# Cross projection in half-precision parts, maximum split on GpSimd, and the causal mask as 32x64 tiles

**Profiler page.** One profiled execution on the slowest core, in us unless ns is written; L12 is line 12 of the kernel. 1 busy time (PEld: TensorE's weight loads), 2 busy tenths in 40 slices (PEclk: granted clock), 3 DMA queues, 4 the chain that ended last, 5 costly groups with the idle time before them and its releaser, 6 DMA issues.

```text
span 750.7 us, 42808 instructions
## 1 busy us (share of the span) xinstructions
PE 674.7 (90%) x17986; PEld 554.8 (74%) x17986; DVE 661.8 (88%) x1652; ACT 564.7 (75%) x1350; POOL 461.1 (61%) x794
## 2 busy tenths in 40 slices
PE   0469999999999999999999999999999999999773
PEld 0247788888888887778878888788888788887662
DVE  6357999999999999999999999999999999999742
ACT  1357888888888887888888888888888888888531
POOL 7333666667666666567666666666666676666432
PEclk9979999999999999999999999999999999999865
DMA  6233222222222222222222222222222222222100
GB/s 194 61 71 85 37 39 41 39 43 43 41 39 41 44 43 39 39 42 45 40 39 41 45 43 42 37 41 46 41 38 42 43 45 40 37 43 42 30 19 12
DMA packets 167760, 34.34 MB, mean 46 GB/s; under 512 B 142096, under 2 KB 167056, under 8 KB 167568
## 3 DMA queue, kind: packets, MB, share of 16 engines
q1 hardware_dynamic: 166560, 29.80, 20.0%
q10 hardware_dynamic: 1008, 1.80, 0.7%
HBM read 10.58 MB, written 4.19 MB: 20 GB/s over the span
## 4 chain that ended last, share of the span: by engine, by line
DVE 62%; PE 18%; issue 10%; DVEq 3%; POOL 0%; ACT 0%; POOLq 0%
PE psum L802 15%; DVE self_neg_max L728 10%; DVE cross_neg_max L728 10%; DVE self_inv_sum L739 7%; DVE cross_neg_max L734 5%; DVE cross_inv_sum L739 5%; DVE ffn_hidden L765 3%; DVE rot_a L708 3%; DVE rot_b L711 3%; DVEq L603 3%; DVE moments L610 2%; DVE self_neg_max L734 2%; DVE ffn_gated L757 2%; DVE cross_qk L721 2%; PE psum L856 2%
## 5 line engine op out<-in xcount | busy, mean ns | idle before, releaser
L382 POOL TENSOR_TENSOR rot<-rot_a,rot_b 128x256 f32<-128x256 f32 x64 | 46.6, 729 | 114.9 <-DVE rot_b L711 114.9
L429 POOL TENSOR_TENSOR ffn_hidden<-ffn_hidden 128x384 f16<-128x384 f32 x64 | 59.0, 922 | 73.0 <-ACT ffn_hidden L551 73.0
L535 ACT ACTIVATE cross_stacked<-psum 128x1024 f16<-128x1024 f16 x64 | 65.5, 1024 | 22.0 <-PE psum L856 22.0
L728 DVE TENSOR_REDUCE cross_neg_max<-psum 128x16 f32<-128x1024 f32 x64 | 78.4, 1224 | 1.2 <-PE psum L802 0.5
L728 DVE TENSOR_REDUCE self_neg_max<-psum 128x16 f32<-128x1024 f32 x64 | 78.2, 1222 | 0.6 <-PE psum L802 0.4
L527 ACT ACTIVATE cross_probs<-psum 128x1024 f32<-128x1024 f32 x64 | 65.6, 1025 | 10.4 <-PE psum L802 3.4
L535 ACT ACTIVATE self_stacked<-psum 128x1024 f16<-128x1024 f16 x64 | 65.5, 1024 | 7.3 <-PE psum L856 3.5
L739 DVE RECIPROCAL cross_inv_sum<-psum 128x128 f32<-128x128 f32 x64 | 60.5, 945 | 7.6 <-PE psum L802 7.6
L739 DVE RECIPROCAL self_inv_sum<-psum 128x128 f32<-128x128 f32 x64 | 60.5, 945 | 6.1 <-PE psum L802 6.1
L527 ACT ACTIVATE self_probs<-psum 128x1024 f32<-128x1024 f32 x64 | 65.2, 1018 | 0.7 <-PE psum L802 0.6
L372 POOL TENSOR_TENSOR rstd<-var_eps,minus_half 128x3 f32<-128x3 f32 x70 | 61.4, 877 | 5.5
(11 more groups left out here) (129 smaller groups left out, 2025.0 us busy)
## 6 DMA issues: line engine op xcount, KB each, us to landing
self_key_diag<-self_stacked SPq DMA_DIRECT2D x256, 32.0 KB, 2.4
cross_key_diag<-cross_stacked SPq DMA_DIRECT2D x256, 32.0 KB
context<-in_ctx SPq DMA_DIRECT2D x64, 64.0 KB
out_x<-x_all SPq DMA_DIRECT2D x64, 64.0 KB, 1.8
x_all<-in_x SPq DMA_DIRECT2D x3, 896.0 KB, 6.1
x_all<-in_x SPq DMA_DIRECT2D x1, 832.0 KB, 11.9
w_int<-in_w_int ACTq DMA_DIRECT2D x1, 576.0 KB, 7.8
pick<-in_c_pick ACTq DMA_DIRECT2D x1, 512.0 KB, 7.8
```

Source lines behind the costliest of these rows:

```text
L382: pool.tensor_tensor(rot[:].rearrange("p a h d -> p (a h d)"), rot_a[:].rearrange("p a b -> p (a b)"), rot_b[:].rearrange("p a b -> p (a b ...
L429: pool.tensor_tensor(F.hidden16[:, 1], F.hidden[:], F.hidden16[:, 0], ALU.subtract).then_inc(F.hidden_low, 1)
L535: act.activation(s.stacked[:, p.u].rearrange("p a n -> p (a n)"), s.lin.bitcast(F16), ACT.Copy).then_inc(s.stacked_ready, 1)
L728: dve.tensor_reduce(s.neg_max[:], s.scores.rearrange("p b (h k) -> p (b h) k", k=SEQ), AX.X, ALU.max, negate=True).then_inc(s.max_ready, 1)
```

**Timings so far.**

| what | before |
|---|---|
| median of 3 runs (lowest to highest) | 749.15 us (747.34 to 751.4) |
| the profiled execution: its time, its span | 752.5 us, 750.7 us |
| busy share of the span: PE, DVE, ACT, POOL | 90%, 88%, 75%, 61% |
| chain that ended last, shares of the span | DVE 62%, PE 18%, issue 10%, DVEq 3% |
| granted PE clock, mean over the span | 0.968 |
| start of the self maximum in the chain, three steps | 401.66, 412.50, 422.83 us |
| PE busy in the float32 cross projection, whole run | 54.8 us in 256 matmul records |
| PE starts around 404 us: turn of the cross inputs, next stage | 404.01, 404.26 us |

**Computes.**

```python
def reference(x, ctx, ...):
    # causal self-attention, rotated q and k, a decay per head added to the scores
    x = x + self_attention(_layernorm(x), Wqkv, Wo, log_xi, pi_gate, e_gate)
    # cross attention: queries from x, keys and values from ctx (64 tokens a sequence)
    q = _layernorm(x) @ W_q.T + b_q;  k = ctx @ W_k.T + b_k;  v = ctx @ W_v.T + b_v
    x = x + softmax(heads(q) @ heads(k).T / sqrt(8)) @ heads(v) @ W_o.T + b_o
    # gated feed-forward, int32 weights / 127, hidden 384
    h = silu(_layernorm(x) @ wg.T) * (_layernorm(x) @ wu.T)
    return x + h @ wd.T
```

**Patch.** Four things. The cross weights and both cross inputs are split into float16 high and low parts (weights once on DVE, inputs for each pair on POOL), turned as four float16 blocks, and projected by three products with the scale taken out afterwards. `split_max` moves from DVE to POOL. The causal mask is added by eight matmuls of 32 rows each in place of two of 64 rows. The high half of every input split is written by a `tensor_scalar` in place of a `tensor_tensor` with a tile of ones, and the engines' lists are put in another order, some stages with another lag. (The new constants and buffers are left out below.)

```diff
@@ sync @@
                 load_context(at(2))
+                spread_keys(B, at(4))
                 spread_keys(A, at(1))
-                spread_keys(B, at(3))
@@ gpsimd @@
+            def split_max(s, p):
+                pool.wait_ge(s.max_ready, index(p, 1))
+                halves = s.neg_max[:].bitcast(BF16).rearrange("p (h a) -> p h a", a=2)
+                pool.tensor_tensor(halves[:, :, 0], s.neg_max[:], halves[:, :, 1], ALU.subtract).then_inc(s.max_split, 1)
...
-                pool.tensor_tensor(split[n][:, 0], source, one[:].broadcast_to([128, D]), ALU.mult).then_inc(split_high[n], 1)
+                pool.tensor_scalar(split[n][:, 0], source, 1.0, 0.0, ALU.mult, ALU.add).then_inc(split_high[n], 1)
                 pool.wait_ge(split_high[n], index(p, 1))
                 pool.tensor_tensor(split[n][:, 1], source, split[n][:, 0], ALU.subtract).then_inc(split_done[n], 1)
...
+            def split_cross(p):
+                pool.wait_ge(normed_ready[1], index(p, 1))
+                split_input(2, normed[1][:], B.inputs_turned, p)
...
+            def split_context(p):
+                pool.wait_ge(context_loaded[p.u], half_count(p, 16))
+                split_input(3, context[:, p.u, :], B.inputs_turned, p)
...
+                normalize_ffn(at(7))
+                split_self(at(1))
+                add_out_bias(at(5))
+                split_context(at(3))
+                split_max(B, at(5))
+                hidden_low(at(8))
+                split_ffn(at(7))
+                cross_low(at(4))
                 add_rotation(at(1))
                 inverse_deviation(at(0))
                 split_low(at(1))
-                normalize_ffn(at(6))
-                split_ffn(at(6))
-                split_self(at(0))
-                hidden_low(at(7))
-                cross_low(at(3))
-                add_out_bias(at(3))
+                split_max(A, at(2))
+                split_cross(at(3))
@@ scalar @@
-                act.activation(B.inputsT[:].rearrange("p n t -> p (n t)"), B.lin[:, 0:2 * TOK], ACT.Copy).then_inc(B.inputsT_ready, 1)
+                act.activation(B.inputsT[:].rearrange("p n t -> p (n t)"), B.lin[:, 0:2 * TOK].bitcast(F16), ACT.Copy).then_inc(B.inputsT_ready, 1)
@@ vector @@
-                dve.tensor_tensor(cross_qk[:].rearrange("p a h d -> p (a h d)"), B.lin[:, 0:2 * D], biases[:, 0:2].rearrange("p a d -> p (a d)"), ALU.add).then_inc(cross_qk_ready, 1)
+                dve.scalar_tensor_tensor(cross_qk[:].rearrange("p a h d -> p (a h d)"), B.lin[:, 0:2 * D], 1 / W_SCALE,
+                                         biases[:, 0:2].rearrange("p a d -> p (a d)"), ALU.mult, ALU.add).then_inc(cross_qk_ready, 1)
...
-            def split_max(s, p):
-                dve.wait_ge(s.max_ready, index(p, 1))
-                halves = s.neg_max[:].bitcast(BF16).rearrange("p (h a) -> p h a", a=2)
-                dve.tensor_tensor(halves[:, :, 0], s.neg_max[:], halves[:, :, 1], ALU.subtract).then_inc(s.max_split, 1)
...
-                maximum(A, at(3))
-                split_max(A, at(3))
-                normalize_cross(at(4))
-                invert(B, at(6))
-                scale_mixed(B, at(6))
-                normalize_self(at(1))
-                ffn_gated(at(8))
                 add_residual(B, at(6))
                 ffn_hidden(at(8))
+                maximum(B, at(5))
                 add_qk_bias(at(4))
-                maximum(B, at(5))
-                split_max(B, at(5))
                 invert(A, at(3))
-                ffn_residual(at(8))
                 scale_mixed(A, at(3))
                 rotate(at(1))
                 add_residual(A, at(3))
                 all_moments_after_first(at(0))
+                ffn_residual(at(8))
+                maximum(A, at(2))
+                normalize_cross(at(3))
+                invert(B, at(5))
+                scale_mixed(B, at(5))
+                normalize_self(at(0))
+                ffn_gated(at(7))
@@ tensor @@
-                pe.transpose(B.lin[:, 0:TOK], normed[1][:], ident[:])
-                pe.transpose(B.lin[:, TOK:2 * TOK], context[:, p.u, :], ident[:]).then_inc(B.inputs_turned, 1)
+                turn_parts(B.lin[:, 0:TOK], split[2])
+                turn_parts(B.lin[:, TOK:2 * TOK], split[3]).then_inc(B.inputs_turned, 1)
...
-                mm(B.lin[:, 0:D], B.inputsT[:, 0], w_cross[:, 0:D], True)
-                mm(B.lin[:, D:3 * D], B.inputsT[:, 1], w_cross[:, D:3 * D], False).then_inc(B.qkv_ready, 1)
+                for n, columns in ((0, slice(0, D)), (2, slice(D, 3 * D))):
+                    for m, (part, weights) in enumerate(((0, 0), (0, 1), (1, 0))):
+                        last = mm(B.lin[:, columns], B.inputsT[:, n + part], w_cross16[:, weights, columns], n == 0 and m == 0)
+                last.then_inc(B.qkv_ready, 1)
...
-                for n in range(2):
-                    half = slice(SEQ * n, SEQ * (n + 1))
-                    last = mm(A.scores[:, n, :], future[half], key_is[half], False)
+                for half in range(2):
+                    for c in range(4):
+                        rows = slice(SLOT * c, SLOT * (c + 1))
+                        keys = A.scores[SEQ * (c % 2):SEQ * (c % 2 + 1), c // 2, :].rearrange("p (n k) -> p n k", k=SEQ)
+                        last = mm(keys[:, :, SLOT * half:SLOT * (half + 1)], future_half[rows, half], key_is[rows], False)
                 last.then_inc(A.scores_ready, 1)
...
-                mix(A, at(3))
+                scoresT_first(B, at(5))
                 self_qkv(at(1))
-                scoresT_first(B, at(5))
+                scoresT_rest(B, at(5))
+                project(A, w_self_out, at(3))
                 down(at(8))
-                turn_max(B, at(5))
+                scores(A, at(2))
+                self_mask(at(2))
                 turn_slots(B, at(4))
...
```

More of the change, by code:

```diff
@@ L76, in constants @@
         "c_half": np.eye(128, dtype=np.float16),
-        "c_bfloat": packed(BF16, np.eye(128), np.tile(future, (2, 2)), np.tile(np.eye(SEQ), (2, 8))),
+        "c_bfloat": packed(BF16, np.eye(128), np.tile(future, (2, 1)),
+                          np.tile(future.reshape(2, SLOT, SEQ).transpose(1, 0, 2).reshape(SLOT, 2 * SEQ), (4, 1)), np.tile(np.eye(SLOT), (4, 8))),
         "c_pick": packed(BF16, pick.reshape(128, 2 * HPAIRS * TOK)),
@@ L101, in build @@
         ident16 = sb("ident16", [128, 128], F16)
-        c_bfloat = sb("c_bfloat", [128, 128 + TOK + 8 * SEQ], BF16)
-        identb, future, key_is = c_bfloat[:, 0:128], c_bfloat[:, 128:128 + TOK], c_bfloat[:, 128 + TOK:]
+        c_bfloat = sb("c_bfloat", [128, 128 + 3 * SEQ + 8 * SLOT], BF16)
+        identb, future = c_bfloat[:, 0:128], c_bfloat[:, 128:128 + SEQ]
+        future_half = c_bfloat[:, 128 + SEQ:128 + 3 * SEQ].rearrange("p (n q) -> p n q", n=2)
+        key_is = c_bfloat[:, 128 + 3 * SEQ:].rearrange("p (n k) -> p n k", k=SLOT)
         pick = sb("pick", [128, 2 * HPAIRS, TOK], BF16)
@@ L108, in build @@
         w_self16 = sb("w_self16", [128, 2, 3 * D], F16)
+        w_cross16 = sb("w_cross16", [128, 2, 3 * D], F16)
         w_int = sb("w_int", [128, 3, HIDDEN], I32)
@@ L118, in build @@
         eps = sb("eps", [128, 1])
-        one = sb("one", [128, 1])
         gate_tanh = sb("gate_tanh", [128, 3, HEADS])
@@ L148, in build @@
         weights_split = sem("weights_split")
+        cross_weights_split = sem("cross_weights_split")
         cross_cleared = sem("cross_cleared")
@@ L164, in build @@
         rstd_ready = sem("rstd_ready")
-        split_high = [sem(f"{n}_input_high") for n in ("self", "ffn")]
-        split_done = [sem(f"{n}_input_split") for n in ("self", "ffn")]
+        split_high = [sem(f"{n}_input_high") for n in ("self", "ffn", "cross", "context")]
+        split_done = [sem(f"{n}_input_split") for n in ("self", "ffn", "cross", "context")]
         normed_ready = [sem(f"{n}_normed_ready") for n in ("self", "cross", "ffn")]
         normed = [sb(f"{n}_normed", [128, D]) for n in ("self", "cross", "ffn")]
-        split = [sb(f"{n}_split", [128, 2, D], F16) for n in ("self", "ffn")]
+        split = [sb(f"{n}_split", [128, 2, D], F16) for n in ("self", "ffn", "cross", "context")]
         def attention_state(n, bank, score_bank):
@@ L175, in attention_state @@
             s.lin, s.scores = psum[:, bank, :], psum[:, score_bank:score_bank + 2, :]
-            s.inputsT = sb(f"{n}_inputsT", [128, 2, TOK], F16 if s.causal else F32)
+            s.inputsT = sb(f"{n}_inputsT", [128, 2 if s.causal else 4, TOK], F16)
             s.slots = sb(f"{n}_slots", [128, 2, 2 * HIGH_STEP], F16)
@@ L348, in _ @@
             pool.memset(eps[:], EPS)
-            pool.memset(one[:], 1.0)
             pool.memset(A.slots[:], 0.0).then_inc(self_slots_cleared, 1)
@@ L385, in split_low @@
             @for_live_pairs
+            def split_max(s, p):
+                pool.wait_ge(s.max_ready, index(p, 1))
```

(64 more changed lines are left out.)

**Predicted.** TensorE was to become the bound, with GpSimd and VectorE close. The step falls to about 10.0 us; 0.5 us over some 70 steps is 35 us, hence 714 us, 8 times in 10 between 692 and 742.

**After the run.** The kernel now needs 0.83% less time.

The changed kernel takes 744.2 us (median of 17 runs) against 750.68 us (17 runs of the kernel before): a ratio of 0.9917, 95% interval 0.9901 to 0.9932. It is faster by 6.5 us, where 35 us were forecast.

What follows compares the result with a forecast made beforehand.

Steps and rivals of the forecast that it cites:

- VectorE sets the step, and TensorE stands just behind it: Kernel before, mid-pipeline: VectorE, 95.97% busy, sets the step of about 10.5 us; TensorE, 97.40% busy, is just behind.
- 1.23 us a step comes off VectorE: Both maximum splits leave VectorE, 618 and 612 ns a pair; its nearly 10.1 us busy becomes about 9.3 with gaps.
- The float16 products save TensorE 0.2 us a step: Cross projection on TensorE: three float16 products at 43.4 us, as in the self projection, against 54.8 us in float32.
- the turns and the mask change it by up to 0.1 each: On TensorE, turns (0.25 us start to start) and mask (25.4 us in all) change by at most 0.1 us each.
- GpSimd at 9.2 us a step: GpSimd rises from 7.0 us a step: four more halves at about 0.43 us, two small splits at least 0.2 each.
- ACT with 0.2 us more: ACT copies 256 more columns, adding about 0.2 us to its 8.8 us.
- the feared 836: Cost in ns of the existing two-operation tensor_scalar on GpSimd, which the new one for the high halves might share.
- the way to slower: Four tensor_scalar at 836 ns bring GpSimd to about 10.9 us a step, about 785 us; slower had chance 0.10.
- The step falls to about 10.0 us: With TensorE as the bound at about 9.9 to 10.0 us, the pipeline's step falls from about 10.5 us.
- 0.5 us over some 70 steps: Last term of the forecast: 0.5 us saved in each of some 70 pipeline steps, 35 us in all.

**Why the prediction was wrong.**

**The main cause.** The change made the kernel 6.5 us faster and not 35, because TensorE, which became the bound, has no slack for anything that comes late. A step (one pass through the engines' lists) takes 9.97 us where nothing is late, but 10.44 us in the mean. Two kinds of lateness make up most of the 29 us between. The four transfers that spread the cross keys have 4.4 us from their first issue to their use in a short step (median of all 4.70), against 7.96 us before, and TensorE waits 23.3 us for them in 28 places. And TensorE stops at a fixed place in every 256 of its instructions, for 3.4 us in all.

What makes the keys late is read from the trace: in the 17 steps in which a 16 KB load of instructions began 2.5 to 3.5 us after the first issue, the last transfer landed 1.00 to 1.28 us after that load's end, and TensorE waited each time; no run moved these loads alone. Taking the keys' lateness away exposes the other: without those transfers (later pairs reading old keys) the kernel took 732.0 us, 12 us less than the 744.2 us of the changed kernel, and the stops grew to 15.2 us, the longer ones ending 1.2 to 1.7 us behind the end of such a load. With 36 more instructions a step on top, over the same columns, the time went from 732.0 to 742.4 us and the stops to 22.4 us. With one TensorE stage moved ahead of the keys' first use, for 0.49 us more slack, the waits fell from 23.3 to 11.3 us. That the new order of the lists took the slack away is read from the two traces; the old order with the rest of the change was not run.

**VectorE sets the step, and TensorE stands just behind it: right.** Before, 50 of 63 steps were 10.4 to 10.6 us long and VectorE held 62% of the chain that ended last; after, 5%. With the splits put back on VectorE alone the kernel took 753.5 us, so the move is worth 9.3 us and is the whole gain; in that kernel too, though, TensorE holds the largest part of the chain (46%) and VectorE 17%.

**1.23 us a step comes off VectorE: too much.** VectorE's busy time fell from 661.8 to 605.1 us, 0.89 us a pair. Two lines of before, the busy times and the cross normalization:

```profile
PE 674.7 (90%) x17986; PEld 554.8 (74%) x17986; DVE 661.8 (88%) x1652; ACT 564.7 (75%) x1350; POOL 461.1 (61%) x794
...
L682 DVE TENSOR_SCALAR cross_normed<-x_all,moments,rstd 128x128 f32<-128x128 f32 x64 | 24.3, 380 | 1.8 <-POOL rstd L372 1.7
```

The cross normalization, which now stands right behind the self maximum, rose from 380 to 611 ns. A self split took 180 ns in the pairs in which it did not meet GpSimd's subtraction into `self_slots`, and 667 ns in the median in those in which it did. So most of the 0.6 us that the forecast took off VectorE for a split was a wait for GpSimd, and the normalization inherited it: 615 to 685 ns where it meets that subtraction, 346 ns where it does not. The Trainium skill, "Advanced Engine Details and Errata", section "VectorE Performance Modes", notes that VectorE's second SBUF port is shared with GpSimd, and that GpSimd's instructions and VectorE's two-port ones block each other. The trace agrees in part: the normalization ends 79 to 84 ns behind GpSimd's subtraction in all 62 such pairs, but the self normalization, of the same form, takes 338 ns under GpSimd's feed-forward normalization; no trace shows which ports an instruction used.

**The float16 products save TensorE 0.2 us a step, the turns and the mask change it by up to 0.1 each: the saving is too much, and worth nothing here.** The forecast took 43.4 us for the products, from the self projection's three matmuls a pair; the cross projection has six, and they measured 31.4 and 21.2 us, 52.6 in all, against 54.8 us in float32. With the cross inputs and weights float32 again the shortest step is 10.06 us in place of 9.97, and the kernel takes 743.4 us, the same. The new mask was not run alone; its matmuls took 26.4 us against 25.4.

**GpSimd at 9.2 us a step, ACT with 0.2 us more: right in kind.** GpSimd went from 461.1 to 554.8 us over 64 pairs, 1.46 us a pair more, to about 8.5 us a step (the forecast's own terms add up to 9.1); ACT went from 564.7 to 580.5 us, 0.25 us a pair more. The high halves take 301 ns, not the feared 836, so the way to slower, put at about 785 us, did not come about (counted like the forecast itself, 0.4 us over some 70 steps, it would have been 777 us); the splits cost nothing on the path.

**The step falls to about 10.0 us: right for a step in which nothing is late, and in part by luck,** since with float32 inputs, without the saving that the forecast counted, it still falls to 10.06 us.

**"0.5 us over some 70 steps": the step that failed.** The step of 9.97 us was multiplied by all steps, as if each could be that short. Before, most steps were 10.5 us: the keys had 3.6 us more than in a short step now, TensorE waited for them nowhere, and it stopped for its instructions 1.2 us in all. In the new order only 20 of 63 steps are at most 10.05 us; the mean is 10.44 us, and 63 x 0.47 = 29 us are lost. The diff puts the copies, the spreading and the use of the cross keys at new places in three lists, and the prediction did not follow that transfer from its issue to its use; it counted nothing for waits of the new bound.

**What to carry to other kernels.**

When the engine that bounds a pipeline is relieved, the next one's shortest step is a floor and not a forecast: before it is multiplied, follow each transfer from issue to use in the new order and ask what slack is left for a late one. Slack is worth having in the order of the lists even where it looks free to spend. Moving a short operation off a busy engine returns its length less the wait that its neighbour inherits, so look at what the same operation takes where nothing stands in its way (here 180 ns in place of 667). On an unrolled kernel that keeps TensorE full, the number of its instructions can be a cost beside its columns: here 36 more a step cost 10.4 us with the keys' transfers gone.

**What the runs showed of the hardware that was not expected.**

- TensorE's instructions come in 16 KB packets on queue q8, one for every 256 of its instructions (148 loads; 157 with 2,304 more instructions), each taking 0.88 to 1.6 us. In the kernel without the cross keys' transfers it stops for up to 1.4 us at one place in each block and, after the longer stops, goes on 1.2 to 1.7 us behind the load's end.
- Where such a load began 1.5 to 3.5 us after the first of the four key issues, the keys were used over 5.0 us after it in 20 of 23 steps, and otherwise in 3 of 41. Where it began 2.5 to 3.5 us after, the last of the four transfers landed 1.00 to 1.28 us behind the load's end in all 17 steps.
- Every VectorE operation that began while GpSimd's subtraction of 128x256 elements into `self_slots` (674 ns) ran, ended only behind it, in all eight traces: after the change a 128x128 `tensor_scalar` took 615 to 685 ns in 62 of 64 pairs and 346 ns in the other two.
- A `tensor_scalar` with two constants on GpSimd takes 301 ns for 128x128 elements, the one with two per-partition operands 801 ns in the same kernel, and the `tensor_tensor` with ones that it replaced took 400 ns before.
